# Second expert layer by sorted rows instead of masked dense products, with statistics on GpSimd and a wider pipeline over batches

## The diff under test

The second expert layer gathers rows by expert. VectorE computes for each row a place in a list of 21 tiles of 128 rows (`NJ1`): one tile for each of the 16 experts and 5 (`NV`) for what an expert has beyond 128 rows. GpSimd scatters the six row tiles of a batch to memory (`xs1_dram`), SyncE loads the 21 tiles back, TensorE turns them and multiplies each tile with one expert's weights (and adds the bias as a product of three bf16 parts), SyncE stores the results, and GpSimd gathers them by row. The third part becomes a pipeline of 11 unrolled rounds in which four stages of neighbouring batches (gates, fuse, routing, and experts with the final mix) lie side by side. On GpSimd a round holds the gather, the power of the variances, then two groups of three scatters. The window statistics move to GpSimd, between the attention steps, four steps at a time, with powers for the reciprocal and the root. The front part zeroes two buffers of 21 tiles and stores expert weights and bias parts in memory.

Of the diff, the plan, the statistics, and the new parts of SyncE, TensorE and GpSimd, with the last items of VectorE:

```diff
+GATES = {
+    "feat": (11, 12, 0, 0, 0),
+    "g1": (13, 14, 0, 0, 0),
+    "g2": (15.5, 16.5, 0, 0, 0),
+    "g3": (18, 18.5, 0, 0, 0),
+}
+FUSE = {
+    "fuse": (5, 7, 0, 0, 0),
+    "wo": (8.6, 0, 11.5, 14.5, 0),
+    "x4n": (0, 0, 16.5, 0, 0),
+}
+ROUTE = {
+    "x4t": (0.5, 2, 0, 0, 0),
+    "route": (3, 5.5, 5, 0, 0),
+    "pick": (8, 0, 6.5, 0, 0),
+    "rank": (0, 0, 9, 15.5, 0),
+    "tiles": (0, 0, 10.5, 0, 0),
+    "rest": (0, 0, 0, 15.9, 0),
+    "keep": (0, 0, 13.9, 0, 0),
+    "y0": (0, 0, 18.5, 0, 0),
+    "rows": (0, 0, 0, 0, 26.5),
+    "weights": (0, 0, 0, 0, 30),
+}
+END = {
+    "gather": (0, 0, 0, 0.5, 0),
+    "mix": (0, 0, 20.5, 0, 24),
+}
+FFN1 = (6, 7, 0, 0, 8)
+FFN1_STEP = 1.9
+def third_plan(engine, i):
+    out = []
+    for kind, items, b in (("end", END, i - 3), ("route", ROUTE, i - 1), ("fuse", FUSE, i), ("gates", GATES, i + 1)):
+        out += [(at[engine], kind, x, b) for x, at in items.items()] * (0 <= b < B)
+    out += [(FFN1[engine] + FFN1_STEP * n, "ffn", x, i - 2) for n, x in enumerate(ffn1_pieces())] * (0 <= i - 2 < B)
+    return [(kind, x, b) for _, kind, x, b in sorted(out, key=lambda item: item[0])]
+def third_part(engine, run):
+    for i in range(B + 3):
+        run(third_plan(engine, i))
...
+            def load_weights(b, j):
+                need(sp, s["up1_ps"], NJ1 * b)
+                settle(sp, s["sp_passed"])
+                e = sp.value_load(eid1[0:1, NV * b + j:NV * b + j + 1], min_val=0, max_val=E1 - 1)
+                sp.dma_start(wb[:, E1 + j, :], wb_dram[bass.ds(e, 1), :, :].rearrange("a d f -> d (a f)")).then_inc(s["wv_ready"], 16)
+            def third(kind, item, b):
+                if item == "weights":
+                    sp.wait_ge(s["eid1_sb"], b + 1)
+                    for j in range(NV):
+                        load_weights(b, j)
+                elif item == "rows":
+                    need(sp, s["turn1_ps"], NG1 * b)
+                    sp.wait_ge(s["scattered1"], 16 * NT * (b + 1))
+                    for i, (j, k) in enumerate(LOADS1):
+                        sp.dma_start(xs1[:, j:k, :], xs1_dram[b % 2][j * P:k * P, :].rearrange("(n p) c -> p n c", p=P)
+                                     ).then_inc(xs1_loaded[i], 16)
+                elif kind == "ffn" and item[0] == "up":
+                    g = item[1]
+                    n = len(group1(g))
+                    sp.wait_ge(s["out1_sb"], NG1 * b + g + 1)
+                    need(sp, s["gathered1"], 16 * NT * (b - 1))
+                    sp.dma_start(ys1_dram[b % 2][4 * g * P:(4 * g + n) * P, :].rearrange("(n p) c -> p n c", p=P),
+                                 ys1[(NG1 * b + g) % 3][:, 0:n * C].rearrange("p (n c) -> p n c", c=C)).then_inc(ys1_stored[g % 3], 16)
+                elif item == "mix":
+                    sp.wait_ge(s["y_sb"], b + 1)
+                    for wt in range(WT):
+                        n = ROWS[wt]
+                        sp.dma_start(out_view[b, wt * P:wt * P + n, :, :],
+                                     h_all[0:n, b, :].rearrange("p (t c) -> p t c", c=C)[:, wt:NT:WT, :]).then_inc(s["y_stored"], 16)
+            def run(items):
+                for kind, item, b in items:
+                    third(kind, item, b)
+            sp.wait_ge(s["t_scored"], NT * STEPS)
+            sp.dma_start(wb[:, 0:E1, :], wb_dram.rearrange("e d f -> d e f")).then_inc(s["wb_ready"], 16)
+            third_part(SP, run)
...
+                elif kind == "ffn" and item[0] == "turn":
+                    g = item[1]
+                    pe.wait_ge(xs1_loaded[4 * g >= LOADS1[1][0]], 16 * (b + 1))
+                    need(pe, s["turn1_sb"], NG1 * b + g)
+                    for j in group1(g):
+                        last = nc.tensor.transpose(ps[:, 6, (j % 4) * P:(j % 4 + 1) * P], xs1[:, j, :], ident[:, :])
+                    last.then_inc(s["turn1_ps"], 1)
+                elif kind == "ffn" and item[0] == "up":
+                    g = item[1]
+                    pe.wait_ge(s["turn1_sb"], NG1 * b + g + 1)
+                    need(pe, s["out1_sb"], NG1 * b + g)
+                    pe.wait_ge(s["wb_ready"], 16)
+                    if group1(g)[-1] >= E1:
+                        pe.wait_ge(s["wv_ready"], 16 * NV * (b + 1))
+                    for j in group1(g):
+                        o = ps[:, 7, (j % 4) * P:(j % 4 + 1) * P]
+                        nc.tensor.matmul(o, xs1_t[(NG1 * b + g) % 2][:, (j % 4) * P:(j % 4 + 1) * P], wb[:, j, 0:C], start=True, stop=False)
+                        nc.tensor.matmul(o, ones_bf[0:PARTS, :], wb[0:PARTS, j, C:BW].bitcast(BF16),
+                                         start=False, stop=True).then_inc(s["up1_ps"], 1)
+            def run(items):
+                for kind, item, b in items:
+                    third(kind, item, b)
...
+            STATS_AT = (0, 4, 12, 14)
+            STATS_OPS = 20
+            def flat(a):
+                return a[:, :, :].rearrange("p j t -> p (j t)")
+            def window_stats(g, part):
+                c = Chain(pool, s["stats_step"], STATS_OPS * g + STATS_AT[part])
+                these = bass.ds(g * SLOTS, SLOTS)
+                if part == 0:
+                    pool.wait_ge(s["o_copied"], SLOTS * (g + 1))
+                    settle(pool, s["pool_passed"])
+                    st = stat_all[:, these, :].rearrange("p j (q t) -> p j q t", t=NT)
+                    c.mark(nc.gpsimd.tensor_copy(sum_g[:, :, :], o_all[:, these, :].rearrange("p j (t v) -> p j t v", v=VD)[:, :, :, HD]))
+                    c.mark(nc.gpsimd.tensor_copy(sq_g[:, :, :], st[:, :, 1, :]))
+                    c.link(nc.gpsimd.tensor_copy(low_g[:, :, :], st[:, :, 2, :]))
+                    c.mark(nc.gpsimd.tensor_tensor(flat(inv_g), flat(sum_g), minus_one[:, 0:1].to_broadcast((P, SLOTS * NT)), ALU.pow))
+                    return
+                c.sync()
+                settle(pool, s["pool_passed"])
+                if part == 1:
+                    nc.gpsimd.tensor_copy(inv_all[:, these, :], inv_g[:, :, :])
+                    c.mark(nc.gpsimd.tensor_tensor(flat(sq_g), flat(sq_g), flat(inv_g), ALU.mult))
+                    c.link(nc.gpsimd.tensor_tensor(flat(sum_g), flat(sum_g), flat(inv_g), ALU.mult))
+                    c.mark(nc.gpsimd.tensor_tensor(flat(sq_g), flat(sq_g), flat(inv_g), ALU.mult))
+                    c.link(nc.gpsimd.tensor_tensor(flat(var_g), flat(sum_g), flat(sum_g), ALU.mult))
+                    settle(pool, s["pool_passed"])
+                    c.link(nc.gpsimd.tensor_scalar(flat(var_g), flat(var_g), -1.0 / L, 0.0, ALU.mult, ALU.add))
+                    c.link(nc.gpsimd.tensor_tensor(flat(var_g), flat(var_g), flat(sq_g), ALU.add))
+                    settle(pool, s["pool_passed"])
+                    c.link(nc.gpsimd.tensor_scalar(flat(var_g), flat(var_g), 1.0 / (L - 1), 0.0, ALU.mult, ALU.add))
+                    c.mark(nc.gpsimd.tensor_tensor(flat(var_g), flat(var_g), flat(var_g), ALU.mult))
+                elif part == 2:
+                    c.mark(nc.gpsimd.tensor_tensor(flat(low_g), flat(low_g), flat(inv_g), ALU.mult))
+                    c.mark(nc.gpsimd.tensor_tensor(flat(var_g), flat(var_g), quarter[:, 0:1].to_broadcast((P, SLOTS * NT)), ALU.pow))
+                else:
+                    for f, src in enumerate((sum_g, var_g, inv_g, low_g)):
+                        c.mark(nc.gpsimd.tensor_tensor(feat_g[:, :, :, f], src[:, :, 0:WT].rearrange("p j w -> p w j"),
+                                                       src[:, :, WT:NT].rearrange("p j w -> p w j"), ALU.add))
+                    c.sync()
+                    settle(pool, s["pool_passed"])
+                    c.mark(nc.gpsimd.tensor_scalar(feat_g[:, :, :, 0], feat_g[:, :, :, 0], 0.5 / L, 0.0, ALU.mult, ALU.add))
+                    c.link(nc.gpsimd.tensor_scalar(feat_g[:, :, :, 1:4], feat_g[:, :, :, 1:4], 0.5, 0.0, ALU.mult, ALU.add))
+                    settle(pool, s["pool_passed"])
+                    nc.gpsimd.tensor_copy(feat_all[:, :, these, :], feat_g[:, :, :, :]).then_inc(s["feat_ready"], 1)
...
+                    if slot == SLOTS - 1:
+                        if not first:
+                            window_stats(g - 1, 0)
+                    elif not (isinstance(g, int) and g < 2):
+                        window_stats(g - 2, slot + 1)
...
+            def scatter1(b, tiles):
+                pool.wait_ge(s["pos1_sb"], b + 1)
+                pool.wait_ge(s["xs1_zeroed"], 32)
+                for loaded in xs1_loaded:
+                    need(pool, loaded, 16 * b)
+                for t in tiles:
+                    nc.gpsimd.indirect_dma_start(out=xs1_dram[b % 2], out_offset=bass.IndirectOffsetOnAxis(ap=pos_all[0:ROWS[t], b, t:t + 1], axis=0),
+                                                 in_=x4[b % 2][0:ROWS[t], t, :], in_offset=None).then_inc(s["scattered1"], 16)
+            def third(kind, item, b):
+                if item == "wo":
```

(165 more changed lines are left out.)

355 lines of the change are left out of this document (148 added, 207 removed), and 3 rows, old and new, of the table s.

## The program it belongs to

```python
# gate of two attentions, per window of two rows
gate_in = concat([_window_stats(attn1, ws), _window_stats(attn2, ws)], axis=-1)   # mean, std, max, min
hid = relu(gate_in @ gw1 + gb1)
hid = relu(hid @ gw2 + gb2)
alpha = sigmoid(hid @ gw3 + gb3)
fused = alpha_full * attn1 + (1.0 - alpha_full) * attn2
out = einsum('bhqk,bhkd->bhqd', fused, v)            # then @ Wo, added to h
...
# second expert layer, E = 16, on the normalised rows xf of all batches
logits = xf @ switch_w.T + switch_b
probs = softmax(logits, axis=-1)
route_probs, routes = max(probs, axis=-1), argmax(probs, axis=-1)
pos = cumsum(one_hot(routes, E), axis=0)[routes] - 1
keep = pos < int(1.2 * N / E)
y = einsum('ecd,efd->ecf', buf, expert_w) + expert_b  # buf: each row under its expert
out = where(keep, y[routes, pos], xf) * route_probs   # added to h
```

## Where the time went without the edit

| what | before |
|---|---|
| time, median of 3 runs | 2353.9 us (2348.48 to 2357.05) |
| the profiled execution | 2351.4 us, span 2349.6 us |
| busy: PE, DVE, ACT, POOL | 1790.2, 1895.2, 1615.2, 721.8 us |
| stretch 1968 to 2031 us: PE, DVE, ACT, POOL busy of 63 us | 48.86, 46.79, 14.11, 29.36 us |
| granted TensorE clock in that stretch | 0.81 |

### Profiler output for the unedited kernel

One profiled execution on the slowest core, in us unless ns is written; L12 is line 12 of the kernel. 1 busy time (PEld: TensorE's weight loads), 2 busy tenths in 40 slices (PEclk: granted clock), 3 DMA queues, 4 the chain that ended last, 5 costly groups with the idle time before them and its releaser, 6 DMA issues.

```text
span 2349.6 us, 45036 instructions
## 1 busy us (share of the span) xinstructions
PE 1790.2 (76%) x10824; PEld 880.8 (37%) x10824; DVE 1895.2 (81%) x3806; ACT 1615.2 (69%) x3249; POOL 721.8 (31%) x1298
## 2 busy tenths in 40 slices
PE   5888888745877888788877888788877737777776
PEld 4777878631222222222222222222222223333333
DVE  4356555547999999999999999999999537776777
ACT  2344444435999999999999999999999602222222
POOL 1234433311222222222222222222222254454552
PEclk7899999975999999999999999999999757887888
DMA  2467776742111111111111111111111000000000
GB/s 72 140 167 208 208 203 187 212 110 45 31 31 31 29 29 31 31 30 29 30 31 31 29 29 31 31 30 29 29 31 31 6 1 7 7 7 8 7 7 14
DMA packets 176061, 132.07 MB, mean 56 GB/s; under 512 B 44432, under 2 KB 162648, under 8 KB 175992
## 3 DMA queue, kind: packets, MB, share of 16 engines
q1 hardware_dynamic: 156024, 106.30, 16.3%
q10 hardware_dynamic: 16384, 18.89, 3.8%
q0 software_dynamic: 3584, 6.12, 0.8%
HBM read 98.38 MB, written 32.78 MB: 56 GB/s over the span
## 4 chain that ended last, share of the span: by engine, by line
ACT 30%; PE 27%; issue 24%; DVE 9%; POOL 6%; ACTq 3%; DMA 1%; SPq 0%; POOLq 0%; DVEq 0%
ACT x_t L1156 9%; PE ps L879 7%; PE ps L859 6%; ACT xr_t L1156 6%; ACT rest L1147 3%; ACT x L1147 3%; POOL pw_out L1414 3%; ACT xf_t L1156 3%; PE ps L997 2%; ACT h_cur L1161 2%; PE ps L682 2%; PE ps L782 2%; PE ps L846 1%; POOL xs_dram L1314 1%; ACTq L1118 1%
## 5 line engine op out<-in xcount | busy, mean ns | idle before, releaser
L1633 DVE TENSOR_REDUCE stat<-ps 128x1 f32<-128x746 f32 x768 | 700.8, 913 | 6.7 <-PE ps L846 6.7
L859 PE MATMUL ps<-parts 99*128 99x373 bf16 (+1 forms) x1536 | 391.6, 337 | 140.4 <-ACT x_t L1156 61.7
L846 PE MATMUL ps<-parts 96*128 96x373 bf16 (+1 forms) x1536 | 390.6, 337 | 136.4 <-ACT rest L1147 59.5
L879 PE MATMUL ps<-x_t,v_head 128*17 128x373 f32 (+1 forms) x1536 | 316.3, 490 | 0.0
L1156 ACT ACTIVATE x_t<-ps 128x746 f32<-128x746 f32 x384 | 307.8, 802 | 8.1 <-PE ps L859 8.1
L1377 POOL CAST mp<-stat 128x6 bf16<-128x6 f32 x128 | 24.0, 188 | 868.3 <-DVE stat L1633 868.3
L846 PEld LDWEIGHTS ps<-parts 96*128 96x128 bf16 (+1 forms) x1536 | 107.7, 110 | 470.5 <-ACT xin L1147 120.3
L859 PEld LDWEIGHTS ps<-parts 99*128 99x128 bf16 (+1 forms) x1536 | 107.8, 109 | 386.1 <-ACT x_t L1156 166.0
L1147 ACT ACTIVATE xin<-ps,stat 128x746 f32<-128x746 f32 x192 | 171.0, 891 | 11.0 <-DVE stat L1633 9.9
L1399 POOL TENSOR_TENSOR stat<-stat,plus_half 128x6 f32<-128x6 f32 x128 | 170.6, 1333 | 15.1 <-POOL mp L1387 7.1
L1639 DVE TENSOR_REDUCE stat<-x_t 128x1 f32<-128x746 f32 x192 | 174.3, 908 | 0.0
(11 more groups left out here) (270 smaller groups left out, 3269.2 us busy)
## 6 DMA issues: line engine op xcount, KB each, us to landing
arena<-in_L_ffn_w SPq DMA_DIRECT2D x176, 256.0 KB, 3.6
parts<-parts_dram SPq DMA_DIRECT2D x896, 24.0 KB, 1.7
parts_dram<-parts ACTq DMA_DIRECT2D x256, 72.0 KB, 2.2
parts<-parts_dram SPq DMA_DIRECT2D x128, 72.0 KB, 1.8
max_dram<-mp_t SPq DMA_DIRECT2D x512, 1.1 KB
parts<-parts_dram SPq DMA_DIRECT2D x128, 48.0 KB, 1.7
arena<-xs_dram SPq DMA_DIRECT2D x16, 256.0 KB, 2.9
ys_dram<-arena SPq DMA_DIRECT2D x16, 256.0 KB, 3.1
```

The costliest lines, as they stand in the source:

```text
L846: last = nc.tensor.matmul(ps[0:m, 2 * (t % 2) + r, 0:W], q_st[slot][0:SK, c0:c0 + m], k_st[slot][0:SK, r * PITCH:r * PITCH + W], start=Tru ...
L859: last = nc.tensor.matmul(ps[0:m, 4 + r, 0:W], k_st[slot][0:STACK, c0:c0 + m], q_st[slot][0:STACK, r * PITCH:r * PITCH + W], start=True, s ...
L879: last = nc.tensor.matmul(ps[c:c + VD, bank, 0:W], v_head[slot // 2][0:m, k, :], e_ring[n_slot(slot, k)][0:m, r, 0:W], start=(kt == 0), st ...
L1633: nc.vector.tensor_reduce(stat[slot][:, 0, t:t + 1], ps[:, 2 * (t % 2):2 * (t % 2) + 2, 0:W], XY_AXES, ALU.max, negate=True).then_inc(s["n ...
```

## On the chip

The kernel now needs 7.1% less time.

The changed kernel takes 2185.16 us (median of 4 runs, 2183.27 to 2191.66) beside 2354.39 us for the kernel before: a ratio of 0.9289, 95% interval 0.9263 to 0.9316. That is 169 us less. The profiled execution took 2191.66 us, its span is 2189.9 us.

The account below looks back on a forecast made before the run. VectorE and TensorE together, with the waits between them, were to set rounds of about 29 us; attention's end near 1873 plus 304 us of rounds made 2177, a few us of front part 2182 us, range 2135 to 2235.

Parts of the forecast that it names:

- The dense products as the limit of a batch: In the batches, some 54 us apart, TensorE spends about 30 us each on all sixteen experts, 48 products of 0.63.
- The fill: Ahead of the batches, from about 1873 to 1935.92 us, statistics, a 15.63 us power, gates and first routing stand unoverlapped.
- Statistics between attention steps: On GpSimd in attention, two powers of about 4 us each per four steps fit into its 868.3 us of waits.
- The rival in which GpSimd lengthens each step by 2 us: Statistics on GpSimd lengthen each of 128 attention steps by over 2 us, giving about 2440 us; chance of slower 0.02.
- What sets a round: In the new third part a round takes about 29 us, set by VectorE and TensorE together with the waits between them.
- its half of the step: VectorE keeps fuse, norm and routing and gains positions and weighted adds, about 26 us a batch.
- GpSimd, put at 15 us: In a batch GpSimd pays one power and twelve indirect transfers at about 1.1 us, 15 us.
- The terms for TensorE: Per batch, 12 to 15 us for 21 added turns and products; with the chain's own 12, 25 to 30 us.
- The sum: After attention ends near 1873, rounds of 15, 24, 28, six of 29, then 27, 24, 12 make 304: 2177 us.
- The front part: Zeroing and weight staging there add a few us, taking 2177 to 2182 us.

## Looking back

### Why the prediction was right, and where its steps missed

The forecast was 2182 us; 2185.2 us was measured. The direction and the total are right, but errors of the sum cancel, which is luck, and one step put too little weight on what made the gain.

**The main cause.** The third part became shorter because four stages of neighbouring batches run side by side: the distance between batches fell from 54.7 us to 31 us. In the old order the chain of one batch (gates, fuse, norm, routing, mask, bias) waits from engine to engine, and the next chain begins only when it has ended. With all dense expert work left out and nothing in its place, the kernel before took 2260.6 us, 92 us less, and its batches were still 45.6 us apart; with the long power cut short too, 44.9 us. In turn, the changed kernel with its stages one after another took 2538.0 us, 82 us a batch, 185 us more than the kernel before. So the sorted layer brings the gain only where the stages overlap. Of the 169 us, 33.6 us are the shorter fill (below).

Two things stay open here. Without the dense work TensorE was granted 0.50 to 0.54 of its clock in the third part, against 0.79 to 0.92 with it (from 1968 us on), so the 45 us are those of the chain at half the clock. TensorE is busy for 20.3 of them, nearly all on the chain; at the full clock it would be up to 10 us less, an estimate, and the chain alone would still need some 35 us. And the pipeline with the dense layer was not tried: with 30 us of dense products beside the chain's own 28.2 - 19.7 = 8.5 us, TensorE alone would need some 38 us a round, an estimate. By it the pipeline could hold some 16 of the 24 us a batch, and the small layer the rest.

**The dense products as the limit of a batch.** The prediction set the 54 us beside the 30 us of products and the masked adds, and took a round's length from the engines' loads. The 30 us hold (29.96 us of TensorE from 1995.1 to 2049.8 us), though not by the 0.63 us a product that it multiplied: the mean in its row is 0.764 us, products at half the clock included. It named the waits between the engines, but did not see that the old chain alone already needs 45 us at the clock it gets. For the new kernel the reckoning by loads works better, since there the stages overlap.

**The fill.** The power of 15.63 us, the statistics and the gates were said to stand unhidden ahead of the first batch, and the first two to leave with the change. They did: the fused rows of the first batch are turned 33.6 us earlier. Some 19 us of that are the statistics and the power (1873 to 1892.2 us before), most of the rest is that the gates and the fuse of the first batch, 15 us before (1892.2 to 1907.5 us), now run in part beside the last attention steps: the last gate product starts at 1866.0 us, the last attention product at 1870.9 us. With the power cut short in the kernel before the time fell by 15 us, so only the first of eight set the time.

**Statistics between attention steps.** Two powers of about 4 us per four steps were said to fit into GpSimd's waits. They took 4.16 us each, the wait of GpSimd fell from 868.3 to 481.8 us, and the attention part took 1301.8 us against 1304.0. The rival in which GpSimd lengthens each step by 2 us did not happen.

**What sets a round.** 29 us by TensorE and VectorE together was the forecast; 31.0 to 31.5 us were measured at a granted clock of 0.77, by TensorE with 28 us of work. VectorE was put at 26 us and is busy for 18.9, so its half of the step was wrong. GpSimd, put at 15 us, has 15.0 to 15.7. The terms for TensorE, 12 to 15 us for the sorted layer and 12 for the chain, add up to 24 to 27 us, not to the 25 to 30 that were given. The sorted layer keeps TensorE busy for 19.7 us: its turns and products take 14.9, and the bias product beside each product, which was not priced, 19.3 / 4 = 4.8 us a round. The chain's own work is 8.5 us.

Without the bias product the kernel took 2158.1 us, 27 us less. Of the 24.5 us that its five rounds gained, 15.3 lie in one round, which ran at 0.81 of the clock instead of 0.50; the other four gained 2.3 us each where TensorE's work fell by some 9 us. Close behind TensorE stands a loop through GpSimd and SyncE, 28.5 to 29.0 us long in that run: the scatters, the load of the sorted rows, the store of the last results, the gather, the power, and the next scatters. In SyncE's order the load, which waits for the scatters, stands ahead of the store, so results that were ready at 1970.5 us went out at 1979.1 us, and the gather began at 1986.1 us. Another order on SyncE was not tried.

**The clock.** No term of the sum was for TensorE's clock. The first full round ran at 0.50 of it, that is at 1.2 GHz of 2.4, and took 42.2 us instead of 31; the last rounds, from 2111 us on, ran at 0.50 as well. The run without the bias product shows a fall, in its windows of 5 us and in the timeline of TensorE:

```profile
1970.00:1975.00 5.00, 2.31 (x20) 1.98 (x18) 4.83 (x16) 1.09 (x2) 4.09 (x4) 1.00 0.34 100
1975.00:1980.00 5.00, 1.54 (x6) 1.14 (x6) 3.59 (x15) 1.09 (x2) 1.24 (x2) 0.52 0.23 59
```

```profile
1975.48 1.54 PE L1060 MATMUL ps<-ident,xf 128*128 128x128 f32 x6 [2.26 <-DVE xf L1874]
1981.92 1.11 PE L1095 MATMUL ps<-ident,v_all 128*128 128x128 f32 x4 [4.90 <-DMA v_all<-xs_dram]
```

With 1.00 up to 1975 us and 0.52 in the mean of the next 5 us, the clock fell at about 1975.2 us, at the end of a wait of 2.26 us for VectorE's fused rows, after 2.31 us of work in 5. The wait for the sorted rows, 4.90 us, began only at 1977.0 us. The Trainium skill ("TensorE: Matmul & The Clock Gate", the section on HAM oscillation) says that waits for transfers between groups of matmuls throttle the array again. This trace does not show that case: the clock was already at half when the wait for the transfer began.

**The sum.** It counted six full rounds and six partial ones, twelve, where eight batches in a pipeline of four make eleven. That is 29 us too many. The eleven rounds took 316 us, not the 275 that the forecast's lengths give for eleven: the first two 33 instead of 39, the third 37 instead of 28, the next five 165 instead of 145, and the last three, at half the clock, 81 instead of 63. The one round too many and the rounds too short cancelled but for 12 us. The front part was to cost a few us more: attention begins 5.7 us later, yet its last product ends at 1871.7 us against 1873.0.

### What to carry to other kernels

Before work is taken out of a stage, ask how long the chain of one item is when nothing runs beside it, and at which clock: here the batches were 54.7 us apart, and still 45 us with the dense work gone, as TensorE's clock fell with the work. Splitting the chain into stages of neighbouring items brought 31 us. The new layer alone was a loss: without the pipeline the sorted layer cost 185 us, and even leaving the dense layer out with nothing in its place saved only 92 us in the old order. Count the rounds of a pipeline (items plus stages minus one), and price filling and draining rounds at the clock that TensorE has there.

### What was not expected of the hardware

TensorE at half its clock was not always a TensorE that waits. In the windows of 10 us of the changed kernel:

```profile
1930.00:1940.00 10.00, 9.53 (x57) 6.50 (x56) 6.61 (x24) 4.79 (x9) 8.29 (x7) 1.00 0.28 86
1940.00:1950.00 10.00, 8.37 (x38) 6.69 (x37) 1.75 (x5) 1.69 (x3) 0.05 (x1) 0.58 0.74 215
...
1960.00:1970.00 10.00, 10.00 (x29) 5.36 (x30) 6.11 (x25) 3.42 (x6) 8.19 (x7) 0.50 0.19 58
1970.00:1980.00 10.00, 10.00 (x39) 7.27 (x37) 3.88 (x10) 2.42 (x5) 0.91 (x1) 0.50 0.20 60
```

The clock fell from 1.00 at about 1941.5 us, and in the 20 us before that TensorE had no wait of over 0.8 us. By the profile the engine is then busy all through from 1960 to 1980 us, and the clock stays at 0.50; the profile's ends of matmuls are modelled, so its busy time is no proof that the array is full. In the kernel with GpSimd's six scatters put ahead of its power it was another round, from 2008 to 2051 us, that ran at half the clock and took 42.6 us. Why one round falls to half the clock and its neighbours do not, no run here shows.
